# One list schedule for four engines in a graph aggregation and expert layer, and a raw batch normalised in two pieces

## The diff under test

`schedule()` is written anew. It is a list scheduler over four engines: PE, ACT, DVE and SP. Every step of every engine has a duration, the steps that it needs, and a rank. The loop takes the engine that can begin first, among its steps those that can begin within 0.2 us of the earliest (`NEAR`), and of these the one of the best rank; a step's result is available to other engines after a lag per engine. Units that are open later rank behind (`BEHIND` for PE). POOL is not scheduled, but the scheduler reckons when rows land: 1.275 us for each gather, counted from 34.5.

The second raw batch is normalised by two steps of six activations each (`rowpart`, `PARTS = 2`) with the deviation as a step of its own (`rowstd`). Before, one step `rows` held the deviation, the wait for VectorE's shifts, and all twelve activations. The two counts of smaller nodes for D1 and D2 (`counted`) become one step of TensorE and stand behind batch 3; before they stood behind batch 0. No instruction that computes is added or taken away on any engine.

```diff
-    put("dve", 39.0, "rowstats", 1)
-    put("act", 44.0, "rows", 1)
-    put("dve", 44.6, "rowshifts", 1)
...
+PARTS, OPEN = 2, 2
+NEAR, BEHIND, HURRY, FIRST = 0.2, 8, 4.0, 0.7
...
+            for p in range(PARTS):
+                if ("rowpart", p) not in done:
+                    offer(needs(at("rowshifts", 1), at("rowpart", p - 1) if p else 0.0), 3,
+                          ("rowpart", p), 0.5 * BATCH / PARTS)
+                    break
+            if ("rowstd", 1) not in done:
+                offer(needs(at("rowstats", 1)), 0, ("rowstd", 1), 0.3)
...
+        best = None
+        for engine in free:
+            found = [(max(r, free[engine]), rank, item, took) for r, rank, item, took in offers(engine)]
+            if found:
+                begin = min(f[0] for f in found)
+                pick = min((f for f in found if f[0] <= begin + NEAR), key=lambda f: (f[1], f[0]))
+                if best is None or pick[0] < best[1][0]:
+                    best = engine, pick
+        engine, (begin, _, item, took) = best
+        free[engine] = begin + took
+        done[item] = free[engine] + lag[engine]
+        order[engine].append(item)
...
-            load_records(1)
-            load_weights()
-            stored = 0
-            for i in range(2, len(BLOCKS)):
-                load_records(i)
-                if i in (4, 7, 8, 9):
-                    store(stored)
-                    stored += 1
-            for n in range(stored, len(UNITS)):
-                store(n)
+            for name, what in ORDER["sp"]:
+                if name == "load":
+                    load_records(what)
+                    if what == 1:
+                        load_weights()
+                else:
+                    store(what)
...
-                for j in range(b * BATCH, b * BATCH + ACT_ROWS[b]):
+            def normalise_rows(b, lo, hi):
                 act.wait_ge(s_row_shift, b + 1)
+                for j in range(b * BATCH + lo, b * BATCH + hi):
...
-                    pe.wait_ge(s_row_normed, b + 1)
-                    if ACT_ROWS[b] < BATCH:
-                        pe.wait_ge(s_row_normed_v, 1)
+                    pe.wait_ge(s_row_normed, 1 + b * PARTS)
+                    pe.wait_ge(s_row_normed_v, 1)
```

More of the change, by code:

```diff
@@ L103, in block_of @@
     return [(w, t0 // BLOCK) for w, t0, _ in BLOCKS].index((v, g * GROUP // BLOCK))
+PARTS, OPEN = 2, 2
+NEAR, BEHIND, HURRY, FIRST = 0.2, 8, 4.0, 0.7
+COUNT_BEHIND, STATS_BEHIND = 6, 0
 def schedule():
[L110 to L117, removed]
@@ L274, in schedule @@
-    return {e: [item for _, _, item in sorted(o, key=lambda r: r[:2])] for e, o in orders.items()}, units
+    lag = {"pe": 0.35, "act": 0.12, "dve": 0.12, "sp": 2.2}
+    free = {"pe": 34.0, "act": 36.0, "dve": 33.0, "sp": 36.5}
+    order = {e: [] for e in free}
+    done, units, left = {("load", 0): 26.0}, [], {}
+    open_units = []
+    waiting = {"G": list(GATHERED), "D": list(DENSE)}
+    nxt = {"batch": 0, "windows": 0, "select": 0, "place": 0, "build": 0, "built": 0, "onehot": 0,
+           "records": 0, "mult": 0, "load": 1, "store": 0}
@@ new lines, in can_open @@
+    def can_open(u):
+        if u.kind == "G":
+            return needs(at("windows", batches_of(u)[-1]), at("place", batches_of(u)[-1]))
+        return at("mult", u.i, HI - 1)
+    while any(waiting.values()) or open_units or nxt["store"] < len(units):
+        if len(open_units) < OPEN:
+            ready = [(can_open(waiting[kind][0]), kind) for kind in "DG" if waiting[kind]]
+            ready = [(t, kind) for t, kind in ready if t is not None and t <= min(free[e] for e in ("pe", "act", "dve")) + 1.0]
+            if ready:
+                u = waiting[min(ready)[1]].pop(0)
+                units.append(u)
+                open_units.append(u)
+                left[u] = unit_steps(u)
+        best = None
[10 more added lines that the diff above has]
+        order[engine].append(item)
+        name, of = item[0], item[1]
+        if name in nxt:
+            nxt[name] += 1
+        if name == "counted":
+            done[item] += 0.3
+        for u in open_units:
+            left[u] = [s for s in left[u] if (s[1], u) != item]
+        open_units = [u for u in open_units if left[u]]
@@ L277 @@
+    return order, units
 ORDER, UNITS = schedule()
@@ L515, in build @@
         ACT_TILES = (3, 1, 3, 3, 3, 3, 3)
-        ACT_ROWS = (8, 12)
+        ACT_ROWS = 8
         N_LOADS = 11
```

305 lines of the change are left out of this document (158 added, 147 removed).

## The program it belongs to

```python
# x: (3125, 256) f32; 50000 edges (src, dst, weight), sorted by dst
n1 = layernorm(x)
agg = segment_sum(n1[src] * weight[:, None], dst, num_segments=3125)
x = x + agg @ gnn_W.T + gnn_b
n2 = layernorm(x)
shared = relu(relu(n2 @ sW1 + sb1) @ sW2 + sb2) @ sW3 + sb3        # 256 -> 256 -> 128 -> 256
experts = relu(relu(n2 @ eW1[e] + eb1[e]) @ eW2[e] + eb2[e]) @ eW3[e] + eb3[e]   # 4 of them
gates = softmax(n2 @ gW + gb)
top 2 gates of 4, softmax over the two, weighted sum of their experts
x = x + shared + gated
```

## Where the time went without the edit

| | us |
|---|---|
| median of 3 runs | 451.14 (450.53 to 451.99) |
| the profiled execution's own time | 452.13 |
| its span, first to last instruction | 450.3 |
| PE busy, x2410 matmuls | 361.5 (80%) |
| POOL busy | 309.9 (69%) |
| DVE busy | 232.8 (52%) |
| ACT busy | 159.8 (35%) |

### Profiler output for the unedited kernel

The page is one execution under the profiler, slowest core; times in us unless marked ns, Lnnn a source line. Parts: engine busy times, 40 slices in busy tenths (PEclk is TensorE's granted clock), DMA queues, the critical chain, the costliest instruction groups (busy, mean ns, idle before and its releaser), DMA issues.

```text
span 450.3 us, 7469 instructions
## 1 busy us (share of the span) xinstructions
PE 361.5 (80%) x2410; PEld 290.4 (64%) x2410; DVE 232.8 (52%) x905; ACT 159.8 (35%) x332; POOL 309.9 (69%) x319
## 2 busy tenths in 40 slices
PE   0003628879999989898999999998977999789785
PEld 0003425758878877776788876886666887568574
DVE  7799953762414556777352337545830523524242
ACT  2444162522412544352332244443412322232362
POOL 7775776877777777777777777777777777772000
PEclk9999958899999999999999999999998999699999
DMA  6995754344435335444333433434343334332000
GB/s 190 373 322 127 196 125 97 86 109 110 102 106 129 105 101 125 113 113 119 100 100 105 128 106 94 130 98 125 107 117 106 105 107 127 103 102 80 5 13 28
DMA packets 48962, 53.31 MB, mean 118 GB/s; under 512 B 27819, under 2 KB 38810, under 8 KB 48922
## 3 DMA queue, kind: packets, MB, share of 16 engines
q0 software_dynamic: 14784, 40.39, 31.5%
q1 hardware_dynamic: 30442, 9.14, 8.7%
q10 hardware_dynamic: 3696, 3.28, 2.1%
HBM read 46.30 MB, written 6.48 MB: 117 GB/s over the span
## 4 chain that ended last, share of the span: by engine, by line
POOL 45%; PE 20%; issue 17%; DMA 6%; DVE 5%; SPq 3%; ACT 3%; DVEq 0%
POOL rows L662 45%; PE hid_ps L973 5%; DMA x_sb<-in_x 4%; PE agg_ps L922 3%; PE window_ps L877 2%; SPq L570 2%; PE tok_ps L1014 2%; ACT rows L703 1%; PE agg_ps L938 1%; PE tok_ps L1012 1%; PE agg_ps L895 1%; PE mid_ps L959 1%; DMA normalised_rows<-xn_all 1%; SPq L543 1%; PE build_ps L910 1%
## 5 line engine op out<-in xcount | busy, mean ns | idle before, releaser
L662 POOL DMA_INDIRECT rows<-normalised_rows,src_all x284 | 284.7, 1003 | 91.3 <-issue 89.4
L910 PE MATMUL build_ps<-high_node,low_1h 128*128 128x125 f32 x282 | 44.4, 307 | 29.6 <-ACT dense L737 18.8
L922 PE MATMUL agg_ps<-dense,xn_all 128*128 128x256 f32 (+1 forms) x300 | 65.9, 367 | 1.1 <-ACT dense L737 1.1
L910 PEld LDWEIGHTS build_ps<-high_node,low_1h 128*128 128x128 f32 x282 | 40.2, 217 | 34.3 <-issue 20.6
L922 PEld LDWEIGHTS agg_ps<-dense,xn_all 128*128 128x128 f32 x300 | 53.7, 194 | 8.3 <-issue 2.0
L877 PE MATMUL window_ps<-rows,select 128*32 128x256 f32 x616 | 41.8, 403 | 6.5 <-DMA rows<-normalised_rows,src_all 6.4
L973 PE MATMUL hid_ps<-xt,ew_sb 128*128 128x256 f32 (+2 forms) x224 | 46.5, 360 | 0.0
L785 ACT ACTIVATE h<-hid_ps,b_sb 128x256 f32<-128x256 f32 (+2 forms) x84 | 32.7, 442 | 33.4 <-PE hid_ps L973 33.4
L973 PEld LDWEIGHTS hid_ps<-xt,ew_sb 128*128 128x128 f32 x224 | 39.3, 195 | 5.7 <-issue 1.6
L1379 DVE TENSOR_TENSOR x<-agg_ps,x_sb 128x512 f32<-128x512 f32 (+1 forms) x14 | 8.9, 632 | 64.6 <-issue 44.4
L737 ACT ACTIVATE dense<-build_ps 128x500 f32<-128x500 f32 (+1 forms) x36 | 22.9, 635 | 43.1 <-PE build_ps L910 41.4
(11 more groups left out here) (143 smaller groups left out, 542.7 us busy)
## 6 DMA issues: line engine op xcount, KB each, us to landing
rows<-normalised_rows,src_all POOLq DMA_INDIRECT x284, 2.8
x_sb<-in_x SPq DMA_DIRECT2D x6, 512.0 KB, 10.6
normalised_rows<-xn_all ACTq DMA_DIRECT2D x6, 512.0 KB
out<-y SPq DMA_DIRECT2D x10, 256.0 KB
records<-in_rec SPq DMA_DIRECT2D x144, 1.5 KB, 5.3
ew_sb<-in_ew SPq DMA_DIRECT2D x1, 512.0 KB
out<-y SPq DMA_DIRECT2D x4, 128.0 KB
rows<-in_x,src_first POOLq DMA_INDIRECT x24, 4.0
```

The source lines that it names most:

```text
L662: pool.indirect_dma_start(rows[:, b % RING * BATCH + pos, :], None, table[:, :], bass.IndirectOffsetOnAxis(ap=src_all[:, c:c + 1], axis=0) ...
L910: last = pe.matmul(build_ps[:, j * width:(j + 1) * width], low_1h[:, k % RING, j, :], high_node[:, k % RING, j, :, :].rearrange("p h n -> ...
L922: last = pe.matmul(dense_ps[:, k * PAIR:k * PAIR + tok], xn_all[:, h, k * P:(k + 1) * P], dense[:, h, 0:tok], start=(h == 0 and k == 0), s ...
```

## On the chip

Change in run time: -2.1%.

| | before | after |
|---|---|---|
| median of 10 runs | 450.95 (445.43 to 452.91) | 441.24 (437.62 to 443.94) |
| ratio, 95% interval | | 0.9794 (0.9743 to 0.9844) |
| the profiled execution's own time, its span | 452.13, 450.3 | 438.76, 436.9 |

What follows compares the result with a forecast made beforehand. POOL's 284 row gathers, 370 us in a row, were taken as the bound, followed by batch 25's lateness and the tail. 450.3 - 1.7 - 3.6 - 6.7 + 1.5 = 439.8 of span, forecast time 441.3, range 437.5 to 448.

Steps and rivals of the forecast that it cites:

- The tail, -6.7: From batch 25's start to the end, 33.4 us before: the first 19.1 us shrink to 12.3 to 12.4.
- The walk: Step-by-step count of TensorE's work and waits from batch 25 until G10's logits: 12.3 to 12.4 us instead of 19.1.
- this chain is what ends last: In the tail, G10's chain from lin to normalise ends at 11.2 us, after TensorE's work beside it at 10.2.
- The end of the stretch, -3.6: Batches 22 to 25: 42.9 us of TensorE work against 41 of gathers, so batch 25 is 1.9 late, not 5.54.
- The raw batch, -1.7: Second raw batch, halved and brought up: removes POOL's wait of 1.67 us for TensorE; bounds 0 and -1.7.
- the ring: Ring of three allows TensorE a lateness of 29 us, taking up the rest of the 11 us stand.
- Hops without rows, +1.5: Allowance of 1.5 us for two or three hops between engines in the tail's new order that have no row.
- Added waits at 0: Counts behind batch 3 delay D1's records and G1's steps queued behind: bounded at 0 to 1.7 us, taken as 0.
- A: TensorE stays late: batch 25 keeps its 5.54 us or more; span 443.4, time 444.7, up to 449.6; chance 0.14.
- B: TensorE waits for rows and its clock drops, costing 10 us: about 451, no change; 0.09 together with D.
- C: Denser VectorE steps lengthen all gathers to 1.08 us, adding 22 us: 463, slower; chance 0.07.
- D: Lists differ but the chip runs the same: batch 25's lateness and tail trade places, 451; 0.09 together with B.

Runs made afterwards that it cites:

- e12: The kernel before, unchanged, profiled a second time: 449.79 us, ratio 0.9994.
- e2: The kernel after with the new order up to batch 20 and the old order from there on: 450.89 us, ratio 1.004.
- e5: The kernel before with G7's last layer moved beside G8's chain on TensorE and its final addition behind G8's normalise: 452.24 us, ratio 1.0106.
- e9: The kernel before with e5's two moves, and D2's deviation moved behind the copy of G8's turned tiles on ScalarE: 449.24 us, ratio 1.0032.
- e1: The kernel after with the old order up to batch 20 and the new order from there on: 439.53 us, ratio 0.9779.
- e3: The kernel after with the second raw batch normalised in one step instead of two: 438.58 us, ratio 0.9761.
- e6: The kernel after with G10's merge and lin moved behind the last third of G9's first layer: 439.32 us, ratio 0.9808.
- e4: The kernel after with the scheduler reckoning 1.303 us per gather from 36.4 instead of 1.275 from 34.5: 442.08 us, ratio 0.9841.
- e7: e4 with G10's deviation moved behind G9's third relu on ScalarE: 442.56 us, ratio 0.9922.
- e8: The kernel before with 72 further VectorE products of two SBUF inputs, two behind each step of one-hots: 474.07 us, ratio 1.0586.
- e11: The kernel before with 72 further VectorE sums leaving four numbers per partition, two behind each step of one-hots: 472.63 us, ratio 1.0553.
- e10: The kernel before with 72 further VectorE products with a constant, two behind each step of one-hots: 466.87 us, ratio 1.0424.

## Afterwards

### Why the prediction was right, and where it was not

**Right in the total, with two errors that cancel.** The sum had -1.7, -3.6, -6.7 and +1.5; the profiles have -1.7, -4.0, -7.2 and nothing, and the median moved by 9.7. That 441.3 came within 0.1 us of the median is luck: the tail was right, and the errors of the other terms made up for each other. One reading of the page was loose: POOL's 45% is nine times the costliest line of TensorE (5%), and a little over twice TensorE's 20% as a whole.

**The tail, -6.7, measured -7.2.** It is the term that repeats from profile to profile: 33.4 to 33.7 in five kernels and profiles with the old late order (before, e12, e2, e5, e9), 26.2 to 26.6 in the four with the new one (after, e1, e3, e6). It isn't safe against a further change of the list: e4 and e7 have 30.0 and 31.1. That the late order as a whole brings it is shown by e1 and e2; no run moved D2's three steps alone, so their share in it is read from the profiles. The walk gave 12.3 to 12.4 us from batch 25 to G10's logits; the profile has 422.78 - 410.71 = 12.07, and 14.1 behind it against 14.3. One step of the walk failed, "this chain is what ends last": by e6 G10's chain had over a microsecond of slack behind ScalarE's third relu and table load, and delaying it by 1.6 us cost 0.4. The length came out since G10's normalise is late all the same, held by what stands ahead of its deviation on ScalarE and not by its own sums.

**The end of the stretch, -3.6: in the profiles -4.0, in the median less.** Batches 22 to 25 took 410.71 - 369.34 = 41.4 us, where 42.9 was reckoned, and batch 25 was 1.5 late instead of 1.9. The profile shows the mechanism: the waits of G8's chain are gone and the clock is full. The 1.5 is near the 1.9 by luck as well. Batch 22 begins 0.3 late, TensorE waits 1.6 us for rows in this stretch, and the 32 gathers take 40.1 us and not 41; so the work was 41.4 - 1.6 = 39.8 us, 3.1 less than the 42.9 reckoned. TensorE was on time at batch 23. Batch 24 begins 0.9 us behind the floor although TensorE waits for its rows, which landed late, and the 10.6 us from there to batch 25 exceed the 10.0 of the gathers between. The step that failed is the size of what was there to gain. It was read from one execution, 5.54 us; e12 has 4.3, and the medians, as reckoned next, point to 2 or 3. What the late order as a whole is worth, 448.62 - 439.53 = 9.1 us by e1's medians and 9.9 by its ratio, leaves 2 to 3 us beside the 7.1 of the tail, with an interval of half a per cent, 2.3 us, either way. That e9 shows none of it fits the estimate of 2.4 told with e12, but with one profile of each it is not shown.

**The raw batch, -1.7, worth nothing.** Of the bounds 0 and -1.7, the wrong one was taken. POOL's wait of 1.97 us is in one profile of the kernel before and not in the other, and where it is missing the gathers take as long (e12, e9); the early order alone is not faster (e2), and leaving the wait in costs nothing (e1). That the ring takes up the 11 us of stand holds. In e12 the gather that depended on TensorE began without delay, so the wait was a matter of a microsecond or two either way.

**Hops without rows, +1.5, measured as none.** The tail's waits are 0.47, 0.71, 1.03, 0.71, 0.37 and 0.58, and the walk came out 0.3 us long without any allowance. So the allowance and the raw batch cancel, and the sum without both would be the same.

**Added waits at 0.** Right for the end, but TensorE is later than before in the middle: its batches 12 to 20 begin 0.9 to 3.5 us after their landing (batch 12 at 220.02, its last gather ended at 214.58), where the kernel before was on time from batch 15 to 20. It has caught up at batch 22, 0.3 late.

**The rivals.** A fell: batch 25 is 1.5 us late, with the moved work paid for. B fell as a price at the end: TensorE waits 1.11 and 0.46 us for rows ahead of batches 23 and 24, and the granted clock is full all the same. In the middle its mechanism did act. TensorE waits 2.35 us for rows at 184.20 and 0.82 and 1.01 for copies of built pieces at 193.68 and 195.81; from 196 to 208 the clock is at half, where it was full before, and batch 12 begins 3.5 us late. By batch 22 TensorE had caught up. Windows of TensorE in the kernel after, then one of the kernel before (us, busy and count, clock, DMA share, GB/s):

```profile
196.00:208.00 12.00, 10.13 (x51) 0.50 0.36 100
370.00:384.00 14.00, 13.02 (x92) 1.00 0.42 124
384.00:410.00 26.00, 24.72 (x166) 1.00 0.37 109
410.00:437.00 27.00, 19.86 (x146) 1.00 0.07 22
```

```profile
196.00:208.00 12.00, 11.96 (x87) 1.00 0.38 102
```

The half clock is seen behind 2.62 us of waiting (e4), 1.55 and 1.61 (e7) and the three that sum to 3.7 (before, e2), not behind the 1.11 and 0.46. C fell as a price of this change, since VectorE's operations are the same and only their place differs: what all 284 gathers last beyond 0.946 us each is 16.1 us before, 17.9 in e12, and 16.0 after. As a mechanism it is real, and it is a tax that both kernels pay. The Trainium skill, SBUF — State Buffer, section "Who interferes with whom", infers that generating descriptors isn't held by VectorE's two-input operations; the rows of e8 and the counts above show that an indirect gather is held by them, and the measurement decides. A gather also reads its row numbers from SBUF (`src_all`), though, and no run tells whether that read or the writing of descriptors is what is held. The same section says that a sum (`tensor_reduce`) never contends on this chip, and e11 agrees with its 18 gathers. D fell with the ratio.

**No version is shown to be faster than the kernel after.** e1, e3 and e6 lie within its interval. Removing two-input operations from the stretch of gathers was not tried.

### What to carry to other kernels

Read how much of a wait is the kernel's and how much is one execution's: a second profile of the kernel before had neither POOL's 1.97 us nor 1.2 of TensorE's 5.5, while the tail was the same to 0.1 us. With in-order lists on three engines, a step moved by hand on one engine needs its partners moved on the others: look who stands behind each of its consumers. An exact forecast of one resource (e4's gathers) can cost more in the tail than it brings ahead of it.

### What the runs showed of the hardware that was not expected

A gather can be held by VectorE's operations with two inputs in SBUF, when one runs at 0.1 us after its start; it then mostly ends 0.82 us after such an operation. Four such operations in a row stretched one gather from 0.95 to 2.60 us. Products with a constant do it too (in e10, 13 of the 53 gathers over 1.0 us end 0.12 us after one, and none of the 13 ends 0.82 us after a two-input operation), though eight gathers of e10 with nothing but a product beside them last 0.95 to 0.96; sums don't. Over the kernel it is 16 to 18 of 371 us of gathers, 4 to 5%, and the new schedule did not change it.
